# Edge network normalised by one 128x512 matmul per layer in one PSUM bank, and attention logits in two alternating PSUM banks

**Profile.** The page is one execution under the profiler, slowest core; times in us unless marked ns, Lnnn a source line. Parts: engine busy times, 40 slices in busy tenths (PEclk is TensorE's granted clock), DMA queues, the critical chain, the costliest instruction groups (busy, mean ns, idle before and its releaser), DMA issues. The chain is left out here.

```text
span 6802.9 us, 102789 instructions
## 1 busy us (share of the span) xinstructions
PE 4887.0 (72%) x23586; PEld 3561.4 (52%) x23586; DVE 4978.1 (73%) x8422; ACT 2530.5 (37%) x4330; POOL 4325.7 (64%) x4380
## 2 busy tenths in 40 slices
PE   1788888846888888457777766777775677777488
PEld 1667676735766676334444433444443455445355
DVE  5777777746777777569998876998996599889711
ACT  0455555534555555323333322333332233333200
POOL 3776767637777766267777657777774677777500
PEclk9677777657767777579999878999997688888799
DMA  5655555525555555157776646676773577777666
GB/s 212 143 147 145 142 144 143 139 56 141 144 144 148 141 143 141 54 131 180 179 182 172 165 119 145 178 183 173 178 180 101 136 191 191 186 185 189 167 229 210
DMA packets 1543547, 1067.59 MB, mean 157 GB/s; under 512 B 746802, under 2 KB 1360184, under 8 KB 1543344
## 3 DMA queue, kind: packets, MB, share of 16 engines
q1 hardware_dynamic: 846236, 486.00, 26.4%
q0 software_dynamic: 140192, 282.81, 18.5%
q10 hardware_dynamic: 556916, 296.64, 14.7%
HBM read 686.65 MB, written 463.12 MB: 169 GB/s over the span
## 5 line engine op out<-in xcount | busy, mean ns | idle before, releaser
L651 POOL DMA_INDIRECT rows<-table,ix x4080 | 4036.7, 989 | 1519.2 <-issue 1229.6
L724 PE MATMUL ps<-cst,den 128*128 128x128 f32 x1224 | 385.8, 334 | 832.3 <-DVE num L876 739.7
L676 PEld LDWEIGHTS ps<-cst,rows 128*128 128x128 f32 x4896 | 671.9, 204 | 457.7 <-issue 457.7
L914 ACT ACTIVATE rows<-ps 128x512 f32<-128x512 f32 x1020 | 605.8, 594 | 819.5 <-PE ps L725 812.8
L897 ACT ACTIVATE arg<-dl 128x512 f32<-128x512 f32 x510 | 321.4, 630 | 1563.1 <-DVE dl L842 1111.1
L801 DVE TENSOR_TENSOR_SCAN ex<-fl,ex,ps 128x512 f32<-128x512 bf16 x510 | 646.4, 1267 | 228.5 <-PE ps L685 228.4
L724 PEld LDWEIGHTS ps<-cst,den 128*128 128x128 f32 x1224 | 197.2, 161 | 1046.8 <-issue 921.0
L676 PE MATMUL ps<-cst,rows 128*128 128x128 f32 x4896 | 741.1, 296 | 0.0
L721 PE MATMUL ps<-cst,den 128*128 128x128 f32 x1632 | 460.2, 376 | 343.9 <-ACT rows L914 209.7
L725 PE MATMUL ps<-cst,num 128*128 128x128 f32 x2040 | 655.5, 332 | 0.0
L876 DVE TENSOR_TENSOR_SCAN num<-ps,num,pv 128x512 f32<-128x512 f32 x510 | 648.9, 1272 | 0.0
(11 more groups left out here) (275 smaller groups left out, 9011.9 us busy)
## 6 DMA issues: line engine op xcount, KB each, us to landing
ends<-rows ACTq DMA_DIRECT2D x1020, 256.0 KB
fl<-flags SPq DMA_DIRECT2D x1020, 128.0 KB
xd<-spread SPq DMA_DIRECT2D x1020, 128.0 KB
counts<-M SPq DMA_DIRECT2D x610, 200.0 KB
rows<-table,ix POOLq DMA_INDIRECT x4080
TT<-counts SPq DMA_DIRECT2D x12, 3200.0 KB, 11.0
rows<-counts SPq DMA_DIRECT2D x12, 3200.0 KB, 11.3
spread<-arg SPq DMA_DIRECT2D x51, 512.0 KB, 10.6
```

Of the source, the lines that this page charges most:

```text
L651: pool.indirect_dma_start(out=Gt[s][:, j, h, :], out_offset=None, in_=table[:, :], in_offset=on_axis0(ix[s][:, k:k + 1])) \
L676: last = pe.matmul(cols, rows, ident, start=False, stop=(j == J - 1))
L724: pe.transpose(out[:, i, :, 1, :], part, ident)
L914: act.activation(O[s][:, :, 2 * k:2 * k + 2, :], pN[:, :].rearrange("p (j c f) -> p c j f", j=2, c=2), ACT.Copy) \
```

**Timings so far.**

| | us |
|---|---|
| median of three runs | 6803.6 (6790.6 to 6818.5) |
| profiled execution, its own time | 6804.69 |
| its span in the profile | 6802.9 |
| PE busy | 4887.0 (72%) |
| PE weight loads busy | 3561.4 (52%) |
| DVE (VectorE) busy | 4978.1 (73%) |
| ACT (ScalarE) busy | 2530.5 (37%) |
| POOL (GpSimd) busy | 4325.7 (64%) |

**Computes.**

```python
# L0, per edge, for each of its two layers: softmax over the edges of one target
e = alpha_s[src] + alpha_d[dst]
e = jnp.where(e > 0, e, 0.2 * e)
m = jax.ops.segment_max(e, dst, num_segments=N)
w = jnp.exp(e - m[dst])
denom = jax.ops.segment_sum(w, dst, num_segments=N)
out = jax.ops.segment_sum((w / denom[dst])[:, :, None] * h[src], dst, num_segments=N)
...
# L2, the edge network, which depends on the coordinates of the edge alone
def layer_norm(x, g, b):
    mu = jnp.mean(x, axis=-1, keepdims=True)
    var = jnp.mean((x - mu) ** 2, axis=-1, keepdims=True)
    return (x - mu) * jax.lax.rsqrt(var + 1e-5) * g + b
d = gelu(layer_norm(hood_coords @ Wd1 + bd1, g1, b1))
d = gelu(layer_norm(d @ Wd2 + bd2, g2, b2))
```

**Patch.** In the steps of the two GAT passes, the sum of squares is now taken by one 128x512 product with the block matrix of ones (which leaves each sum on all 64 partitions), into the bank that held the weight product. ScalarE takes Ln from that bank to SBUF and Exp from SBUF back to the bank, full width, and VectorE scales the layer from it in the same step. The batches of three variances, their turning, the selection matrix and the spread products are gone; GELUs are taken one batch earlier. The bank that held variances and roots becomes a second bank for turned logits: chunks alternate between the two, the leaky ReLU writes its result into the same bank, and the turn of a chunk waits for the last reader of the chunk two before it. Set-up loses the selection matrix, and the tail of each GAT pass takes its last layers one after the other.

```diff
         LATE = [m for m in range(G, 2 * (MG - 1) + LAG + 1) if m % 2]
         assert MG % U == 0 and len(LATE) == U and LAG >= 2 * U + 1
-        mu = mspread = pR
-        mv = pV[2][:, 0:U * K]
-        rootT = pV[2][0:U * K, 128:256]
+        mu = pR
...
         mx = [early[0:7, W * j:W * j + W] for j in range(U)]
-        picks = early[0:U * K, U * W:U * W + 64 * U * K]
         msq = sb("msq", [128, W])
-        root = sb("root", [128, U * K])
-        roots = sb("roots", [U * K, 128])
...
             else:
                 pe.wait_ge(sem(f"mlp_in{b % U}"), 16 * (mlp_lap(kind, it, b) + 1))
                 w, x = wd1[:, :], mx[b % U]
-            need(pe, "mlp_kept", mlp_before(kind, it, m))
+            need(pe, "mlp_scaled", mlp_before(kind, it, m))
             pe.matmul(mu[:, :], w, x, start=True, stop=True).then_inc(sem("mlp_products"), 1)
         def mlp_keep(act, kind, it, m):
             act.activation(u, mu[:, :], ACT.Identity, bias=pv4[:, 2 if m % 2 else 5:3 if m % 2 else 6]) \
                 .then_inc(sem("mlp_kept"), 1)
             act.wait_ge(sem("mlp_kept"), mlp_done(kind, it, m))
-            need(act, "mlp_variances", mlp_before(kind, it, m))
+            need(act, "mlp_rooted", mlp_before(kind, it, m))
             act.activation(msq[:, :], u, ACT.Square).then_inc(sem("mlp_squared"), 1)
         def mlp_variance(pe, kind, it, m):
-            i, column = batch_columns(m)
             pe.wait_ge(sem("mlp_squared"), mlp_done(kind, it, m))
-
-            need(pe, "mlp_logged", batch_before(kind, it, i))
-            need(pe, "mlp_roots_kept", batch_before(kind, it, i) - (m < G and m % U == 0))
-            for j in range(J):
-                last = pe.matmul(mv[:, column + 2 * j:column + 2 * j + 2], msq[:, T * j:T * j + T],
-                                 bones[:, 0:128:64], start=True, stop=True)
-            last.then_inc(sem("mlp_variances"), 1)
-
-        def batch_logs(act, kind, it, i):
-
-            n = batch_before(kind, it, i)
-            act.wait_ge(sem("mlp_variances"), mlp_done(kind, it, batch_layers(it, i)[-1]))
-            need(act, "mlp_roots_turned", n)
-            act.activation(root[:, :], mv, ACT.Ln, bias=epsc[:, :], scale=1.0 / D).then_inc(sem("mlp_logged"), 1)
-
-        def batch_roots(act, kind, it, i):
-            act.wait_ge(sem("mlp_logged"), batch_before(kind, it, i) + 1)
-            act.activation(root[:, :], root[:, :], ACT.Exp, scale=-0.5).then_inc(sem("mlp_rooted"), 1)
-
-        def batch_turn(pe, kind, it, i):
-            n = batch_before(kind, it, i)
-            pe.wait_ge(sem("mlp_rooted"), n + 1)
-            need(pe, "mlp_roots_kept", n)
-            pe.transpose(rootT, root[:, :], ident).then_inc(sem("mlp_roots_turned"), 1)
-
-        def batch_keep(dve, kind, it, i):
-            dve.wait_ge(sem("mlp_roots_turned"), batch_before(kind, it, i) + 1)
-            need(dve, "mlp_spread", mlp_before(kind, it, batch_layers(it, i)[0]))
-            dve.tensor_copy(roots[:, :], rootT).then_inc(sem("mlp_roots_kept"), 1)
-
-        def mlp_spread(pe, kind, it, m, product):
-
-            i, row = batch_columns(m)
-            pe.wait_ge(sem("mlp_roots_kept"), batch_before(kind, it, i) + 1)
-            pe.wait_ge(sem("mlp_kept"), mlp_done(kind, it, product))
-            need(pe, "mlp_scaled", mlp_before(kind, it, m))
-            for j in range(J):
-                r = row + 2 * j
-                last = pe.matmul(mspread[:, T * j:T * j + T], picks[:, 64 * r:64 * r + 128], roots[:, :],
-                                 start=True, stop=True)
-            last.then_inc(sem("mlp_spread"), 1)
+            pe.matmul(mu[:, :], bones, msq[:, :], start=True, stop=True).then_inc(sem("mlp_variances"), 1)
+
+        def mlp_root(act, kind, it, m):
+            act.wait_ge(sem("mlp_variances"), mlp_done(kind, it, m))
+            act.activation(msq[:, :], mu[:, :], ACT.Ln, bias=epsc[:, :], scale=1.0 / D).then_inc(sem("mlp_logged"), 1)
+            act.wait_ge(sem("mlp_logged"), mlp_done(kind, it, m))
+            act.activation(mu[:, :], msq[:, :], ACT.Exp, scale=-0.5).then_inc(sem("mlp_rooted"), 1)
         def mlp_scale(dve, kind, it, m):
             u = ring[m % (2 * U)]
-            dve.wait_ge(sem("mlp_spread"), mlp_done(kind, it, m))
-            dve.tensor_tensor(u, u, mspread[:, :], ALU.mult).then_inc(sem("mlp_scaled"), 1)
+            dve.wait_ge(sem("mlp_rooted"), mlp_done(kind, it, m))
+            dve.tensor_tensor(u, u, mu[:, :], ALU.mult).then_inc(sem("mlp_scaled"), 1)
         def mlp_gelus(act, kind, it, i):
...
-        def spread_at(it, c, place):
-
-            m = c - 5 if c % U == 2 and place == 0 else c - 4 if c % U == 2 or (c % U == 0 and place == 0) else -1
-            return m if mlp_here(it, m) else None
-
         def last_layer(it, m):
             while not mlp_here(it, m):
                 m -= 1
             return m
-        def mlp_step_pe(pe, kind, it, c, place):
-
-            if place == 1 and c > 0 and mlp_here(it, c - 1):
-                mlp_variance(pe, kind, it, c - 1)
-            if spread_at(it, c, place) is not None:
-                mlp_spread(pe, kind, it, spread_at(it, c, place), last_layer(it, c - 1))
-            if place == 1 and mlp_here(it, c):
-                if c > 2 * U - 1:
-                    m = last_layer(it, c - 5 if c % U == 1 else c - 4)
-                    pe.wait_ge(sem("mlp_scaled"), mlp_done(kind, it, m))
-                mlp_product(pe, kind, it, c)
-
         def mlp_step_act(act, kind, it, c):
-            if c % U == 0 and c > U:
-                mlp_gelus(act, kind, it, c // U - 2)
-            if c % U == 0 and c > 0:
-                batch_logs(act, kind, it, c // U - 1)
+
             if mlp_here(it, c):
                 mlp_keep(act, kind, it, c)
             if c % U == 0 and c > 0:
-                batch_roots(act, kind, it, c // U - 1)
-            if c % U == 1 and c > 2 * U:
-                mlp_stores(act, kind, it, c // U - 2)
-
-        def mlp_step_dve(dve, kind, it, c, place):
-
-            if c % U == 2 and c > U and place == 0:
-                batch_keep(dve, kind, it, c // U - 1)
-            m = c - 5 if (c % U, place) in ((0, 0), (2, 1)) else c - 4 if (c % U, place) == (0, 2) else -1
-            if mlp_here(it, m):
-                mlp_scale(dve, kind, it, m)
-
+                mlp_gelus(act, kind, it, c // U - 1)
+            if c % U == 1 and c > U:
+                mlp_stores(act, kind, it, c // U - 1)
         def mlp_tail_pe(pe, kind):
-            full = G // U - 1
...
             ek = 128 if kind == "pt" else 64
             VS = 2
+            banks_s = [pS, pV[2]] if gat else [pS, pS]
             def turn(out, s, half, signal):
                 s = c % U
                 n = count(kind, it, c)
                 pe.wait_ge(sem(f"{kind}_gathered{s}"), 2 * J * 16 * (lap(it, c) + 1))
-                need(pe, "combined", n - 1)
-                turn(pS, s, 0, "logits_turned")
+                if gat:
+                    need(pe, "topped", n - 2)
+                else:
+                    need(pe, "combined", n - 1)
+                turn(banks_s[c % 2], s, 0, "logits_turned")
                 need(pe, "weighed", n - VS)
                 turn(pV[c % VS], s, 1, "values_turned")
...
             def step(it, c, first, last):
                 if kind in ("tc1", "tc2"):
                     score(it, c)
-                if gat and c % U == 2 and c > U:
-                    batch_turn(pe, kind, it, c // U - 1)
                 if not (isinstance(it, int) and B * it + c < 2):
                     turn_back(it, c - 2, 1)
                 if not last:
                     count_product(pe, kind, it, c, -1)
                 if c + 2 < G:
                     turn_targets(it, c + 2)
-                if gat:
-                    mlp_step_pe(pe, kind, it, c, 0)
+                if gat and mlp_here(it, c - 1):
+                    mlp_variance(pe, kind, it, c - 1)
+                if gat and mlp_here(it, c):
+                    mlp_product(pe, kind, it, c)
                 if not first:
                     turn_back(it, c - 1, 0)
-                if gat:
-                    mlp_step_pe(pe, kind, it, c, 1)
                 if kind in COUNTED:
                     count_product(pe, kind, it, c, 0)
...
             def step(it, c, first, last):
                 s = c % U
                 n = count(kind, it, c)
+                turned = [pS, pV[2]][c % 2] if gat else pS
+                logit = turned if gat else pR
+                combined = sr if tc or gat else pR
                 dve.wait_ge(sem("spread_out"), n)
                 dve.wait_ge(sem("logits_turned"), n)
                 if combined is pR:
                     need(dve, "differences", n - 1)
-                dve.tensor_tensor(combined[:, :], pS[:, :], ex[s][:, :], ALU.mult if tc else ALU.add) \
+                dve.tensor_tensor(combined[:, :], turned[:, :], ex[s][:, :], ALU.mult if tc else ALU.add) \
```

(33 more changed lines are left out.)

**Estimate beforehand.** No engine is full; a ring of short waits sets the GAT step. Ring 11.4 us, some 14 us every third step, mean 12.3, 0.5 more; times 204 adds about 100 us: 6,905 us, range 6,640 to 7,100.

**After the run.** Run time went up by 1.0%.

| | before | after |
|---|---|---|
| median of six runs each, us | 6810.4 | 6874.9 |
| ratio | 1 | 1.0103 (95% interval 1.008 to 1.0126) |
| span of the profiled execution, us | 6802.9 | 6872.9 |

A forecast was written before the change was run, and what follows sets the result against it.

The forecast's parts named there:

- The closed ring: GAT steps: scale, product, turn backs, evacuation, sources, targets, variance, Ln, Exp and scale again form a ring of about 11.4 us.
- One shared bank as the reason: GAT steps: one bank serving product, variance and root closes the ring; PE stands still in Ln, Exp and scale, 1.9 us.
- Its length: GAT steps: ring about 11.4 us, some 14 us every third step with GELUs, mean 12.3 us, 0.5 us more than before.
- PE's own work: PE in a GAT step: loses about 1.0 us after overlap and keeps 8.8 us of the ring.
- the variance product: PE, each layer: one added product, the size of the present 128x512 one, whose two passes take 1.74 us.
- PE's waits: PE in an ordinary GAT step: stands still 1.9 us in Ln, Exp and scale, and 0.6 us for the evacuation.
- The GELUs: Every third GAT step: GELUs and two table loads, about 5 us of ScalarE, between keeping and rooting a layer; some 14 us.
- The sum: Both GAT passes: mean step 12.3 us, 0.5 us more than before, times 204 steps, about 100 us added.
- The second logits bank: Turned logits in the GAT steps: a second bank removes a wait that hardly shows; no size given.
- The other way: GAT passes: lighter PE holds full clock; ring 9.5 us, mean step 10.6 us, time about 6,560 us; faster given 0.31.

**Why the prediction was right.**

The prediction was 6,905 us, slower, in a range of 6,640 to 7,100; measured were 6,874.9 us against 6,810.4. The main cause of the loss is the order of the new chain on engines that take their work in order; with the order changed, the kernel took 6,582 us. Point by point:

- **The closed ring (right, and the main cause).** It was said that with one root for each layer a ring closes over scaling, weight product, turn backs, sources, targets, variance, Ln, Exp and scaling again, and that waits rather than busy engines would set the step. The trace of the kernel after has VectorE waiting 62.6 us in 200 for the root, where it waited 35.5 us for spread products, and PE waiting 51.6 us for the scaling. With one bank for the logits, one for variance and root, Ln and Exp behind the step's exponentials and the scaling one step later (the GELUs moved by a step with them), the kernel took 6,582 us: 307 us less than with the same banks in the order of the change (6,890), and 3.3% less than the kernel before. So the new normalisation is, in an order that leaves the ring open, 220 us faster than the kernel before (6,803 less 6,582), and the closed order costs some 300; with these banks 87 us of loss remain, in the change itself 65. The three moves were not tried apart. The GELUs' move alone hardly explains the 307 us, since leaving the GELUs out of the change altogether brought 146. How much of it came by way of the granted clock, 0.78 in the new order, was not separated.
- **One shared bank as the reason (wrong).** The prediction let the ring follow from one bank serving product, variance and root. With all logits in one bank, the bank that this frees given to variance and root, and no order changed, the time was 6,890 us, against 6,891 with the logits in one bank and product, variance and root still sharing theirs: PE's wait went from the weight product to the turn back behind it. The order alone closes the ring: root ahead of the exponentials on ScalarE, scaling ahead of the numerator scan on VectorE, and the turn back that needs this scan ahead of the next variance on PE. Whether the other order would help with one shared bank was not tried.
- **Its length (nearly right, in part by luck).** 11.4 us for an ordinary step and 14 us for one with GELUs were forecast, 12.3 us in the mean; measured were 10.48 and 12.85 us, whose mean is 11.7, 14.22 us for the step with GELUs, and in the mean 12.5 us in chunks 13 to 96 and 12.3 over the whole pass. Two terms of the sum were off and partly cancel. PE's own work was put at 8.8 us a step and was 8.5 (338.8 us in 39.9 steps); the variance product, put at 1.74 us, took 1.0 (16.4 us for 16 layers). PE's waits were put at 2.5 us in an ordinary step, 3.4 in the mean with the GELUs, and were 4.0 (51.6 us for the scaling and 12.3 ahead of the turn back, in 16 steps). The ordinary step is not one length either: in the kernel after, one took 10.4 us at a granted clock of 0.84 and another 12.6 us at 0.63, with 36 PE instructions in both.
- **The GELUs (right in place and in what they add to a step).** They stand between keeping a layer and the next root. A step with them took 15.2 us at a granted clock of 0.63, the ordinary step behind it 12.6 at the same clock: 2.6 us, as forecast (14 less 11.4). Leaving them out made the changed kernel 146 us faster and the kernel before 88 us, after which the two differ by 16 us, less than the runs can tell apart. So the GELUs in the ring may make up most of the 65 us, but these runs leave that open.
- **The sum (right for the passes, incomplete behind them).** About 100 us were forecast, and the two passes grew by 51.8 and 48.5 us. What the sum left out is the tail: as layers are now rooted in the next step, fewer are left behind a pass (five scalings in place of nine), and the node update began 49.4 us behind the last subtraction in place of 61.4. That gave back 23 us over both passes; with 7 us in stages whose code is the same, it is the difference between 100 us in the passes and 70 in the span.
- **The second logits bank (right).** It was said to remove a wait that hardly shows. With all logits in one bank again the kernel took 6,891 us, ratio 1.0135 (1.0097 to 1.0173) to the kernel before against 1.0103 (1.008 to 1.0126) with two banks.
- **The other way (did not happen).** A PE at the full clock would have made it faster. PE's busy time in 500 us of the pass fell from 413.8 to 338.8 us, but what it lost became standing still, and the granted clock went only from 0.71 to 0.73. Once the ring was opened it was 0.78.

**What to carry to other kernels.**

Fewer instructions on an engine that is not full need not buy time: here PE had 305 us less to do and the kernel took 65 us longer. Draw the ring of waits that the new order closes, and add up its parts at the clock that the rows show. A result that several engines hand round (here a root) is better used a step later, behind work that doesn't need it; with that, and a bank of its own for the root, the kernel was 307 us faster than with that bank alone, which had moved the wait and left the time. Work that comes in bursts, such as GELUs between two table loads, is best kept from standing between a value and the engine that waits for it; here it made a step 2.6 us longer.

**What was not expected of the hardware.**

The same loop settles into different patterns from one pass to the next: without GELUs, the kernel before took 1124.9 us for the first pass at a granted clock of 0.74 (400 to 900 us) and 1180.4 us for the second at 0.69 (1750 to 2250 us), and with a bank of their own for the roots the changed kernel took 1265.4 us at 0.71 and then 1220.0 us at 0.75. A difference of 0.5 us in the mean step of one pass is therefore not yet a difference of code. Between the kernels before and after it holds, as the two passes of each agree within 3.2 us (1187.8 and 1191.0, 1239.6 and 1239.5) and the six times of one do not overlap those of the other; the change of order, with 1.6 us a step against the change, stands well above it. What makes one pass settle at the one clock and one at the other was not settled.
